# Packed masks kept on chip with late x and h0, and own-block masks straight from f1 and edges by halves

## The edit

Two changes of this kernel are made together.

First, 16 of the 20 packs stay in SBUF, in places that are free by then ("homes": the slots of w2 for the last block, the old unpack buffer, spare parts of f1row and h_own, a new buffer, the four pack slots); four are stored in DRAM and loaded back into one adjacency ring slot. The rows of x and h0 are no longer loaded block by block but as two loads of 1 MB each after the last ring slots fall free, into two further slots, and three slots become unpack buffers, six in all. The three operations that add x and h0 to a unit leave the combine: GpSimd does them for seven units just before the features of the last block.

Second, for own blocks the five compares of VectorE are no longer made one chunk ahead into cmp; one operation compares f1 with the threshold and takes the minimum with the edge byte, straight into mask 1. Only the three tiles that ScalarE compares are still joined by a separate operation, now over 384 words. Mask 2 is made in two halves, and TensorE starts on the first half of a chunk when that half is there. The mask byte becomes 1 in place of 8, and the sums are scaled by 8 when they leave PSUM.

```diff
 PK_SLOTS = 4
-UM_SLOTS = 4
+UM_SLOTS = 6
...
 PACKS = [(r, g - CPO) for r in range(GROUPS) for g in chunk_order(r) if g >= CPO and not known(r, 2 * (g - CPO) + 1)]
 
-STORES = PACKS[:-1]
-LOAD_SLOTS = PK_SLOTS - 1
+HOMES = [("w2", 0), ("um", 0), ("um", 1), ("um", 2), ("um", 3), ("f1row", 0), ("f1row", 1), ("kept", 0), ("kept", 1),
+         ("pk", 0), ("pk", 1), ("h", 0), ("pk", 2), ("pk", 3), ("pk", 0), ("pk", 1), ("h", 1), ("pk", 2), ("pk", 3), ("h", 2)]
+STORED = [n for n, home in enumerate(HOMES) if home in HOMES[n + 1:]]
 BATCHES = [(r, g) for gs in (range(CPO - 1), range(CPO - 1, CPO)) for r in range(2) for g in gs]
-BATCHES += [(r, g) for r, g in sorted(STORES) if r >= 2]
-BATCHES += PACKS[-1:]
+BATCHES += [(r, g) for r, g in sorted(PACKS) if r >= 2]
 STEPS = [(k, r, 2 * g + i) for k, (r, g) in enumerate(BATCHES) for i in range(2) if not known(r, 2 * g + i)]
 F_STEP = min(d for d, (k, r, rj) in enumerate(STEPS) if rj == GROUPS - 1)
 
...
+LAST_SLOTS = [(2 * NCH1 - ADJ_SLOTS + i - 14) % ADJ_SLOTS for i in range(ADJ_SLOTS)]
...
 CLASS_SCALE = 2.0 ** 100
-MASK_BYTE = 8.0
-MASK_BITS = 0x08080808
+MASK_BYTE = 1.0
+MASK_BITS = 0x01010101
+MASK_UP = 2.0 ** 3
...
         feat_sum = sb("feat_sum", [P, IT, FO])
-        xh = sb("xh", [P, 2, 2, UT, FO])
+        kept = sb("kept", [P, 2, CH // 8], U32)
         ident = sb("ident", [P, P])
         ones = sb("ones", [P, P])
...
         masks1 = [m1[:, 0, :], m1[:, 1, :], third[:, 0:CH]]
         masks2 = [m2[:, 0, :], m2[:, 1, :], third[:, CH:2 * CH]]
-        unpacked = [um[:, :, :, :].rearrange("p s m x -> p (s m x)").rearrange("p (m x) -> p m x", m=4)]
+        homes = {("w2", 0): w2[:, T - UT:T, :, :].rearrange("p t s f -> p (t s f)").bitcast(U32)}
+        homes |= {("um", i): um[:, i // 2, i % 2 * 2:i % 2 * 2 + 2, :].rearrange("p m x -> p (m x)").bitcast(U32)
+                  for i in range(4)}
+        homes |= {("f1row", i): f1row[:, i, UR:IB].bitcast(U32) for i in range(2)}
+        homes |= {("kept", i): kept[:, i, :] for i in range(2)}
+        homes |= {("pk", i): pk[:, i, :, :].rearrange("p b x -> p (b x)") for i in range(PK_SLOTS)}
+        homes |= {("h", i): h_own[:, OT + 2 * UT * i:OT + 2 * UT * (i + 1), :].rearrange("p t f -> p (t f)").bitcast(U32)
+                  for i in range(3)}
+
+
+        landed = [adjb[:, LAST_SLOTS[0], i * (CH // 8):(i + 1) * (CH // 8)].bitcast(U32) for i in range(len(STORED))]
+        xh = adjb[:, LAST_SLOTS[1]:LAST_SLOTS[1] + 2, :].rearrange("p s (i t f) -> p s i t f", i=2, f=FO)
+        unpacked = [adjb[:, slot, :].bitcast(U8).rearrange("p (m x) -> p m x", m=4) for slot in LAST_SLOTS[3:]]
         unpacked += [v[:, :, :].rearrange("p s c -> p (s c)").rearrange("p (m x) -> p m x", m=4) for v in (m1, m2, cmp)]
...
+        def pack_words(n):
+
+            return homes[HOMES[n]] if n not in STORED else landed[STORED.index(n)]
+
+        def xh_of(r):
+
+            return [xh[:, r // 4, i, r % 4 * UT:(r % 4 + 1) * UT, :] for i in range(2)]
...
-                eng.wait_ge(xh_in[r % 2], 32 * (r // 2 + 1))
-                then(eng.tensor_scalar(tb, xh[:, r % 2, 1, :, :], k0, None, ALU.mult))
-                then(eng.tensor_tensor(row, row, tb, ALU.add))
-                then(eng.tensor_tensor(row, row, xh[:, r % 2, 0, :, :], ALU.add))
+                if r == GROUPS - 1:
+                    eng.wait_ge(xh_in[1], 32)
+                    then(eng.tensor_scalar(tb, xh_of(r)[1], k0, None, ALU.mult))
+                    then(eng.tensor_tensor(row, row, tb, ALU.add))
+                    then(eng.tensor_tensor(row, row, xh_of(r)[0], ALU.add))
             else:
 
                 eng.wait_ge(*combined(r))
+                eng.wait_ge(S["rows_done"], min(r + 1, GROUPS - 1))
                 eng.wait_ge(S["f_mean_done"], 2)
                 then(eng.tensor_tensor(tb, f_mean[:, :].unsqueeze(1).broadcast_to([P, UT, FO]), spread(empty[:, sl], UT),
...
             def store_pk(n):
-                r, g = STORES[n]
-                sp.wait_ge(S["pack_done"], n + 1)
-                sp.dma_start(pk_dram[r, g], pk[:, n % PK_SLOTS, :, :].rearrange("p b x -> p (b x)"))\
-                    .then_inc(pk_out[n % PK_SLOTS], 16)
-
-            def load_pk(k):
-                r, g = BATCHES[k]
-                slot = batch_slot(k)
-                if k == 0:
-                    for i in range(PK_SLOTS):
-                        sp.wait_ge(pk_out[i], 16 * len(STORES[i::PK_SLOTS]))
-                if k >= LOAD_SLOTS:
-                    sp.wait_ge(S["unpack_done"], 4 * (k - LOAD_SLOTS + 1))
-                sp.dma_start(pk[:, slot, :, :].rearrange("p b x -> p (b x)"), pk_dram[r, g]).then_inc(pk_in[slot], 16)
-
-            def load_xh(r):
-                if r >= 2:
-                    sp.wait_ge(S["comb_done"], r - 1)
+                r, g = PACKS[STORED[n]]
+                home = HOMES[STORED[n]]
+                sp.wait_ge(S["pack_done"], STORED[n] + 1)
+                sp.dma_start(pk_dram[r, g], homes[home]).then_inc(pk_out[home[1]], 16)
+
+            def load_packs():
+                sp.wait_ge(S["edge_done"], 2 * NCH1 - ADJ_SLOTS + 1)
+                for i, n in enumerate(STORED):
+                    r, g = PACKS[n]
+                    sp.wait_ge(pk_out[HOMES[n][1]], 16)
+                    sp.dma_start(landed[i], pk_dram[r, g]).then_inc(pk_in[i], 16)
+
+            def load_xh(s):
+                sp.wait_ge(S["edge_done"], 2 * NCH1 - ADJ_SLOTS + 2 + s)
                 for i, rows in enumerate((x_own, h0_own)):
-                    sp.dma_start(xh[:, r % 2, i, :, :], rows[:, r * UT:(r + 1) * UT, :]).then_inc(xh_in[r % 2], 16)
+                    sp.dma_start(xh[:, s, i, :, :], rows[:, s * OT // 2:(s + 1) * OT // 2, :]).then_inc(xh_in[s], 16)
...
-            stored = r_in = 0
+            stored = 0
             b_next = 2
             for c in range(2, NCH1):
                 load_adj(c)
                 done = c - 4
-                if stored < len(STORES) and done > stored_chunk(stored):
+                if stored < len(STORED) and done > stored_chunk(stored):
                     store_pk(stored)
                     stored += 1
                 if b_next < NB and done >= block_end(b_next - 2):
                     load_f1row(b_next)
                     b_next += 1
-                if r_in < GROUPS and c >= block_end(OB + r_in) - 4:
-                    load_xh(r_in)
-                    r_in += 1
-            for n in range(stored, len(STORES)):
-                store_pk(n)
-            r = 0
-            for k in range(len(BATCHES) - 1):
-                if k >= BATCHES.index((r, CPO - 1)) + PK_SLOTS + 1:
-                    store_out(r)
-                    r += 1
-                load_pk(k)
-            for r in range(r, GROUPS):
+            load_packs()
+            load_xh(0)
+            load_xh(1)
+            for r in range(GROUPS):
                 store_out(r)
             for i in range(2):
...
-                act.activation(low[:, hs, :, :], low_part, ACT.Copy, scale=1.0 / LO).then_inc(S["sums_out"], 1)
+                act.activation(sums[:, b % 2, hs, :, :], high_part, ACT.Copy, scale=MASK_UP).then_inc(S["sums_out"], 1)
+                act.activation(low[:, hs, :, :], low_part, ACT.Copy, scale=MASK_UP / LO).then_inc(S["sums_out"], 1)
 
...
-            def mask1(c):
-                dve.wait_ge(S["cmp_done"], compares(c + 1))
-                dve.wait_ge(S["act_cmp_done"], act_compares(c + 1))
-                dve.wait_ge(S["edge_done"], 2 * (c + 1))
+            def slot_free(c):
                 if c > THIRD:
                     dve.wait_ge(S["mm_done"], c - 2)
                 elif c == THIRD:
                     dve.wait_ge(S["post_done"], OB)
                 elif c >= 2:
                     dve.wait_ge(S["mm_done"], c - 1)
+
+            def direct(c, ks):
+
+                b, g, it, rows, jts = chunk(c)
+                for k in ks:
+                    if k == 0 and g == 0:
+                        dve.wait_ge(f1row_in[b % 2], 16 * (b // 2 + 1))
+                    if k % (jts // 2) == 0:
+                        dve.wait_ge(S["edge_done"], 2 * c + 1 + k // (jts // 2))
+                    cs, j = slice(k * rows, (k + 1) * rows), first_tile(c) + k
+                    dve.scalar_tensor_tensor(masks1[mask_slot(c)][:, cs], f1row[:, b % 2, 0:rows], thr[:, j:j + 1],
+                                             edge[:, c % 2, cs], ALU.is_gt, ALU.min).then_inc(S["cmp_done"], 1)
+
+            def mask1_rest(c):
+
+                rest_of = slice((JG_B - ACT_K_B) * IB_B, CH)
+                dve.wait_ge(S["act_cmp_done"], act_compares(c + 1))
+                dve.scalar_tensor_tensor(masks1[mask_slot(c)][:, rest_of].bitcast(U32), cmp[:, c % 2, rest_of].bitcast(U32),
+                                         MASK_BITS, edge[:, c % 2, rest_of].bitcast(U32), ALU.bitwise_and,
+                                         ALU.bitwise_and).then_inc(S["mask_done"], 1)
+
+            def mask1(c):
```

(104 more changed lines are left out.)

## What the kernel has to compute

```python
h = relu(layernorm(x))                     # 8192 x 256
f1, f2 = h @ a[:F], h @ a[F:]
att = where(adj > 0, leaky_relu(f1 + f2.T, 0.2), -9e15)
U = softmax(att, axis=1)
rowsum = sum(U * 0.5 * U, axis=1)
prop = U @ h; xi = h * rowsum
coe = sigmoid(temp)
feat = coe[2] * (prop - xi) + (1 - coe[2]) * (h + prop - xi)
feat = soft_threshold(feat, 1e-6)
pu = U @ feat
feat_odd2 = feat - coe[3] * pu
feat_even2 = pu + feat_odd2 * rowsum
feat_odd2 = coe[0] * feat_odd2 + (1 - coe[0]) * h0
out = x + coe[1] * feat_even2 + (1 - coe[1]) * feat_odd2
```

## Baseline

| what | value |
|---|---|
| time, median of 3 (lowest to highest) | 1049.7 us (1048.93 to 1052.15) |
| the profiled execution | 1051.48 us, its span 1049.9 us (core 2, the slowest) |
| spans of the eight cores | 1038.9 to 1049.9 us |
| mean granted TensorE clock by core | 0.928 to 0.947 |
| busy over the span: PE, DVE, ACT, POOL | 823.5, 861.6, 755.9, 506.7 us |
| HBM read and written | 288.36 MB, 6.06 MB |
| chunks of own blocks, 560 to 860 us | ACT waits for adjacency transfers 51.2 us; DVE waits for edges 34.4 us |
| 912 us | the adjacency stream ends about here |

### Its profile

One profiled execution on the slowest core, in us unless ns is written; L12 is line 12 of the kernel. 1 busy time (PEld: TensorE's weight loads), 2 busy tenths in 40 slices (PEclk: granted clock), 3 DMA queues, 4 the chain that ended last, 5 costly groups with the idle time before them and its releaser, 6 DMA issues.

```text
span 1049.9 us, 31313 instructions; the slowest of 8 cores (1038.9 to 1049.9 us)
## 1 busy us (share of the span) xinstructions
PE 823.5 (78%) x12525; PEld 806.6 (77%) x12525; DVE 861.6 (82%) x1349; ACT 755.9 (72%) x719; POOL 506.7 (48%) x619
## 2 busy tenths in 40 slices
PE   2966677758676766676879987979899999899783
PEld 2866677757666666675879987979899998899783
DVE  5998999797779678977999999798877978875556
ACT  4787899777867787778779887879787978830011
POOL 2440000880186018601858877684847584855500
PEclk9998899988889999898979999999999999999997
DMA  8997299999999999999999999999999999912021
GB/s 279 312 339 216 74 322 341 317 336 341 345 324 329 337 344 318 343 326 337 317 332 325 318 318 336 326 323 297 331 322 301 344 303 330 328 68 62 27 72 36
DMA packets 49479, 296.45 MB, mean 282 GB/s; under 512 B 5750, under 2 KB 8886, under 8 KB 15670
## 3 DMA queue, kind: packets, MB, share of 16 engines
q1 hardware_dynamic: 49334, 294.45, 85.4%
HBM read 288.36 MB, written 6.06 MB: 280 GB/s over the span
## 4 chain that ended last, share of the span: by engine, by line
DMA 36%; DVE 22%; ACT 15%; issue 12%; PE 11%; POOL 4%; DVEq 1%; SPq 0%; ACTq 0%; POOLq 0%
DMA adjb<-adj 34%; ACT edge L548 10%; DVE m L801 5%; DVE cmp L782 5%; DVE m L795 4%; PE acc L1021 3%; PE acc L1019 3%; PE acc L995 2%; PE acc L997 2%; ACT cmp L540 2%; DMA pk<-mask_scratch 1%; PE acc L968 1%; DVE h_own L801 1%; DVE h_own L795 1%; DVE um L718 1%
## 5 line engine op out<-in xcount | busy, mean ns | idle before, releaser
L1019 PE MATMUL acc<-w,m 128*128 128x132 f16 x3520 | 462.5, 229 | 157.7 <-DVE m L801 148.4
L548 ACT ACTIVATE edge<-adjb 128x2048 uint8<-128x2048 f32 x248 | 469.0, 1908 | 120.3 <-DMA adjb<-adj 120.0
L1019 PEld LDWEIGHTS acc<-w,m 128*128 128x128 fp8e4 x3520 | 364.9, 104 | 169.3 <-issue 169.1
L1021 PE MATMUL acc<-w,m 128*128 128x132 f16 x3520 | 462.8, 232 | 0.0
L1021 PEld LDWEIGHTS acc<-w,m 128*128 128x128 fp8e4 x3520 | 356.4, 101 | 0.0
L782 DVE TENSOR_SCALAR cmp<-f1row,nodes 128x512 uint8<-128x512 f32 (+1 forms) x512 | 353.6, 731 | 0.3 <-DVE small L814 0.2
L795 DVE SCALAR_TENSOR_TENSOR m<-cmp,edge 128x1024 uint32<-128x1024 uint32 x110 | 142.3, 1294 | 97.3 <-ACT edge L548 80.4
L540 ACT ACTIVATE cmp<-f1row,nodes 128x512 uint8<-128x512 f32 (+1 forms) x256 | 197.1, 822 | 24.1 <-DVE m L801 24.0
L1125 POOL TENSOR_TENSOR sums<-sums,low 128x528 f32<-128x528 f32 (+1 forms) x12 | 21.8, 1813 | 351.2 <-ACT low L616 351.2
L995 PE MATMUL acc<-w,m 128*128 128x128 f16 x1344 | 158.3, 222 | 9.4 <-issue 5.5
L997 PE MATMUL acc<-w,m 128*128 128x128 f16 x1344 | 158.3, 222 | 0.0
(11 more groups left out here) (184 smaller groups left out, 1138.0 us busy)
## 6 DMA issues: line engine op xcount, KB each, us to landing
adjb<-adj SPq DMA_DIRECT2D x248, 1024.0 KB, 16.9
w<-x SPq DMA_DIRECT2D x7, 1024.0 KB, 17.6
mask_scratch<-pk SPq DMA_DIRECT2D x19, 256.0 KB, 18.4
pk<-mask_scratch SPq DMA_DIRECT2D x19, 256.0 KB, 3.4
w<-adj SPq DMA_DIRECT2D x4, 1024.0 KB, 20.1
feat_own<-adj SPq DMA_DIRECT2D x2, 1024.0 KB, 26.8
pk<-adj SPq DMA_DIRECT2D x2, 1024.0 KB, 26.2
f1row<-f_scratch SPq DMA_DIRECT2D x4, 512.0 KB, 12.2
```

The lines of the kernel that those rows point to most:

```text
L548: act.activation(edge[:, c % 2, i % 2 * (CH // 2):(i % 2 + 1) * (CH // 2)], half_of(i), ACT.Relu, scale=CLASS_SCALE).then_inc(S["edge_done ...
L1019: pe.matmul(acc[:, i, 0:2 * W], masks1[mask_slot(c)][:, cs].bitcast(F8), w1[:, j, 0, :], start=first, stop=False, skip_group_check=True)
L1021: last = pe.matmul(acc[:, i, 2 * W:4 * W], masks2[mask_slot(c)][:, cs].bitcast(F8), w1[:, j, 1, :], start=False, stop=final, skip_group_ch ...
```

## Timing with the edit

New time over old: 1.0179, so slower.

The changed kernel took 1069.38 us (median, 1068.93 to 1069.94) and the kernel before 1050.68 us beside it: 1.0179 times as long, 95% interval 1.016 to 1.0198. It is 19 us slower; 17 us faster was forecast.

The account below looks back on a forecast made before the run. The prediction took the adjacency stream (DMA) to set the pace until about 912 us, TensorE close behind. It summed 1049.7 - 9 (stream) - 8 (tail) to about 1032.5 us, range 1017 to 1046 us.

Parts of the forecast that it names:

- 17 us faster was forecast: Whole kernel: 9 us from the stream and 8 from the tail, from 1049.7 to about 1032.5 us.
- the transfers set the pace: Adjacency stream until about 912 us: DMA engines busy 0.99 to 1.01 of the time, TensorE close behind.
- gives 9 us: Stream: 5.9 MB less is 18 us of transfers at 327 GB/s; about half counted, since TensorE leaves almost no room.
- freed 0.8 us of VectorE per chunk: Own-block masks: five joined operations about as long as the compares, the join cut from 1.29 to about 0.5 us.
- It does not bound the stage: VectorE in the own blocks: gets lighter by 0.8 us per chunk, but is not what limits the stage.
- its counter-case: TensorE and clock hold the stream, 21 us of GpSimd additions outweigh 12 us of pack waits: about 1055 us; slower: 0.08.
- 12 us for the pack waits: Tail: of VectorE's 15.9 us waiting for packs from DRAM, about 12 on the chain that ended last.
- 5 us for GpSimd's seven additions: Before the last block's features: about 21 us of additions against 15.6 us of GpSimd idle time, some 5 us lost.
- net of 8 us: Tail: gain of about 8 us left from the pack waits after the loss by GpSimd's additions.

Follow-up runs that it names:

- packs alone: Changed kernel with own-block masks put back as before; packs on chip, late x and h0 and mask byte stay: 1042.26 us (ratio 0.9778), on another chip 1036.33 (0.9839).
- masks alone: Kernel before plus only the second part (joined operation, mask halves, mask byte 1), packs and x and h0 as before: 1083.24 us beside 1064.48, ratio 1.0159.

## Afterwards

### Why the prediction was wrong

The main cause: building the own-block masks by the joined operation and by halves made VectorE's work per chunk longer, and VectorE became what the own blocks wait for. With packs, late x and h0 alone the kernel took 1036.3 us where before took 1053.3; with the masks added it took 1071.1 us on the same chip. So the masks cost 34.8 us.

**The stream.** The forecast was that the transfers set the pace, and that taking 5.9 MB out of them gives 9 us. That was right of the kernel before, where ScalarE waited 51.2 us for transfers between 560 and 900 us. With the packs part alone the last first-hop matmul came at 940.9 us, and at 951.8 us in the profile of the kernel before, which is from other runs: 10.9 us earlier. But in that kernel ScalarE waited for no transfer any more, and 37.1 us for VectorE's masks, so the saved bytes were already enough to end the transfers' lead. In the changed kernel the last first-hop matmul came at 970.3 us, the DMA share of the stage was 0.92 in place of 0.99, and ScalarE waited 66.6 us for VectorE and not for transfers. The gain of fewer bytes goes away where bytes are no longer the limit.

**The length of the joined operation: the step that failed.** The forecast took five joined operations for as long as five compares, 0.65 us each, gave no cost to mask 2 in two halves, and so freed 0.8 us of VectorE per chunk. Both the sign and the size were wrong. In the mean the joined operation took 0.88 us against 0.65. The 0.65 was itself a mean over operations of 0.47 to 1.54 us: with GpSimd idle, compares start every 0.40 us and joined operations every 0.66. The remaining join took 0.67 us for 384 words where 1024 had taken 1.31, and mask 2 in two halves 2 x 0.76 us where it had been 1.33 us in one. By these means a chunk costs 1.15 - 0.64 + 0.19 = 0.7 us more. The busy time agrees: VectorE's operations for the own-block masks took 366 us in all before and 413 after, 47 us more over 64 chunks, 0.74 us each. A chunk with GpSimd idle went from 4.3 to 5.44 us.

With the joined operation replaced, in the same place and behind the same waits, by one with a single tensor source (edges left out of it) the kernel took 0.969 of before; with the packs alone, on the same chip, 0.978. So the new order shows no cost of its own while VectorE's work is short enough. With compares and word-wise joins in the new order it took 1053.5 us against the changed kernel's 1070.8.

The Trainium skill, VectorE: DVE Perf Modes, section on mode 2×_2P, says that an operation with one tensor source in SBUF can use both read ports for it and give two results a cycle, and that one with two tensor sources cannot. The two spacings agree in direction: 0.40 us for 512 numbers of one source, 0.66 us with the edge bytes as a second.

**"It does not bound the stage".** The forecast said so of VectorE. From 500 us to the end of the last own-block mask VectorE was busy 384.4 of 436.7 us before, 88%, which left 52 us idle. The change added 44.7 us of work, less than that, but only 19.5 us of it went into the idle time: afterwards 32.8 us were still idle, and the stage was 25.2 us longer. So idle time that is spread over a stage took up only part of the new work. The forecast set VectorE aside since it thought the change made it lighter, and its counter-case named TensorE, the clock and GpSimd, and not VectorE.

**The tail.** The forecast counted 12 us for the pack waits, against 5 us for GpSimd's seven additions, estimated at 21 us beside 15.6 us of idle time. Its net of 8 us should read 7 by its own terms, which changes little. The 12 us were right: with the additions left out the tail, from the last first-hop matmul to the end, was 85.1 us, and 98.1 us before, 13 us shorter. The 5 us were too low. The additions took 24.6 us, and GpSimd had only some 11 us of idle time there (10.95 us in the kernel without them), so the features began 14.6 us after the last first-hop matmul in place of 1.1 us. With the additions the tail was 98.1 us again: they cost 13 us and took back all that the packs gave. With the packs part alone the features began 10.4 us after the last first-hop matmul and the tail was 94.2 us, 3.9 us shorter than before, where 8 us net was forecast. In the kernels with the packs on chip the tail was about 84 us plus the time from the last first-hop matmul to the features' start (1.2, 6.8, 10.4 and 14.6 us gave 85.1, 90.8, 94.2 and 98.1 us). These profiles are from different chips; that of the changed kernel has a tail of 98.0 to 98.1 us on each. Why the idle time shrank from 15.6 us is open.

**What was right.** The packs part alone gained 16.9 us beside before. The forecast's 17 us all came from this part, as it gave the masks no gain in time. By profiles from different chips the split was 11 and 4 us in place of 9 and 8, so that the sum came out this well was partly luck: two errors of opposite sign. On a slower chip the same kernel gained 22.2 us (1042.3 against 1064.5), so the size depends on the chip.

**What stays open.** On that slower chip the masks on top of the kernel before cost 18.8 us, and the two parts' ratios, 0.978 and 1.016, multiply to 0.993. The changed kernel was never timed there; elsewhere it took 1.018, 1.017 and 1.017 of before. It can be estimated: without the additions it took 1063.7 us there, and the additions cost 13 us of tail, which gives 1076.7 us. That is 34.4 us above packs alone and 6.5 us below masks alone on that chip. So the two parts do not add: the saved bytes were worth 22.2 us with the old masks, and by this estimate 6.5 us with the new ones. With VectorE as the limit it makes little difference to the stream how many bytes were saved, which fits. How the 34.8 us divide between the joined operation and the half-size operations with their waits is not settled: putting the old operations back in the new order gave back 17.3 us, but that kernel had 27.2 us of idle time before VectorE's joins and second masks from 560 to 900 us, where the changed kernel had 13.2.

### What to carry to other kernels

Fusing two operations of an engine pays only if the fused form adds less time than the saved operation took; here five joined operations added 5 x 0.26 = 1.3 us with the neighbour idle and the shorter join saved about 0.6. Measure the spacing of starts where the neighbours are idle, since a mean of a group can hold contention. Before a stage is called bound by its transfers, compare the change of every engine's work with that engine's own idle time in that stage, and do not count on all of it; here an engine at 88% had 52 us idle, and of 44.7 us more work 25.2 us lengthened the stage. Work moved to an engine "that is idle there" costs nothing only if it fits in the idle time that is left after the change: look at when its inputs and the engine's work before it are done.

### What the runs showed of the hardware

VectorE and GpSimd lengthened each other's operations. Four joined operations took 2.73 us with GpSimd idle (at 735.58 and 727.75 us of the changed kernel) and 4.82 us at 719.42 us, while it worked on wide tensors (it went on to 725.95 us):

```profile
719.42 4.82 DVE L810 SCALAR_TENSOR_TENSOR h_own<-f1row,nodes,edge 128x512 uint8<-128x512 f32 x4
...
720.17 1.48 POOL L412 TENSOR_TENSOR sums<-sums,low 128x512 f32<-128x512 f32 x1 [0.20 <-POOL feat_own L397]
```

The other side shows in GpSimd's small operations (128x4 numbers). In the kernel before one took 0.20 us while VectorE stood idle ahead of a join; in the changed kernel the same operation took 0.52 us beside joined operations:

```profile
727.47 0.20 POOL L1136 TENSOR_TENSOR nodes<-nodes,small 128x4 f32<-128x4 f32 x1
...
728.23 1.23 DVE L795 SCALAR_TENSOR_TENSOR m<-cmp,edge 128x1024 uint32<-128x1024 uint32 x1 [2.06 <-ACT edge L548]
```

```profile
749.12 0.52 POOL L1200 TENSOR_TENSOR nodes<-nodes,small 128x4 f32<-128x4 f32 x1
```

This is no cost of the change alone: beside the word-wise operations of the kernel before such small ones took about 1.0 us (728.49, 730.05).

The Trainium skill, SBUF — State Buffer, section "Who interferes with whom", says that a VectorE instruction with two SBUF inputs contends with a GpSimd instruction that reads SBUF, and that one in a two-port mode contends with GpSimd too. The traces agree for both forms: joined operations as above, and two compares of the kernel before took 1.81 us (707.41) beside GpSimd's wide operations, where four took 1.67 us with it idle. That the compares ran in a two-port mode is not shown by a trace; it fits their spacing.

The kernel before took 1050.7, 1052.8, 1053.3 and 1064.5 us in four sets of runs, the last three on three different chips, a spread of 1.3%, close to the size of the change itself. A time from one chip is no measure beside a time from another.
